# Cross-attention: score operands stacked hi, lo, hi for two heads at a time, by transfers through HBM

**Profile.** The page is one execution under the profiler, slowest core; times in us unless marked ns, Lnnn a source line. Parts: engine busy times, 40 slices in busy tenths (PEclk is TensorE's granted clock), DMA queues, the critical chain, the costliest instruction groups (busy, mean ns, idle before and its releaser), DMA issues. The chain is left out here.

```text
span 1528.5 us, 33838 instructions
## 1 busy us (share of the span) xinstructions
PE 1405.4 (92%) x10594; PEld 1198.0 (78%) x10595; DVE 1047.0 (68%) x2485; ACT 710.9 (47%) x2193; POOL 543.2 (36%) x483
## 2 busy tenths in 40 slices
PE   6999999999947999999999999999999629999997
PEld 5899989999846888888888888888888417777775
DVE  6888988899845777777777777777777313434433
ACT  7888778878713344344344344344444202222221
POOL 2454454545536234334334334324324121212122
PEclk9999999999987999999999999999999759999999
DMA  3212221222123121101111101111110061001000
GB/s 145 50 43 58 66 60 37 64 62 65 33 65 97 52 66 56 52 21 55 53 40 55 53 21 55 53 42 53 53 30 17 9 214 42 30 28 31 31 28 13
DMA packets 74859, 80.13 MB, mean 52 GB/s; under 512 B 43625, under 2 KB 64585, under 8 KB 74282
## 3 DMA queue, kind: packets, MB, share of 16 engines
q1 hardware_dynamic: 69530, 64.71, 15.3%
q0 software_dynamic: 3968, 7.63, 1.7%
q10 hardware_dynamic: 1296, 7.01, 1.3%
HBM read 66.84 MB, written 12.99 MB: 52 GB/s over the span
## 5 line engine op out<-in xcount | busy, mean ns | idle before, releaser
L829 ACT ACTIVATE down<-b_bank 120x300 f32<-120x300 f32 (+3 forms) x384 | 193.7, 504 | 274.2 <-PE b_bank L726 269.9
L970 DVE TENSOR_REDUCE b_neg_max<-b_bank 125x1 f32<-125x361 f32 (+1 forms) x416 | 212.9, 530 | 103.3 <-PE b_bank L708 103.0
L644 POOL TENSOR_TENSOR b_q_hi<-b_qT_hi,b_block_of 96x500 fp32r<-96x500 f32 (+1 forms) x96 | 109.2, 1161 | 443.9 <-DVE b_qT_hi L912 443.9
L331 POOL TENSOR_TENSOR a_diag<-a_probs,a_ident 100x800 f32<-100x800 f32 x64 | 124.9, 1951 | 219.6 <-ACT a_probs L286 215.4
L286 ACT ACTIVATE a_probs<-a_scores,a_neg_max 100x100 f32<-100x100 f32 x512 | 185.6, 366 | 3.9 <-DVE a_share L378 2.1
L1186 PE MATMUL c_bank<-gate_up,c_x_T 128*128 x512 | 158.5, 463 | 0.6 <-ACT c_x_T L1236 0.6
L708 PE MATMUL b_bank<-b_k_hi,b_q_hi 97*125 97x362 f32 (+1 forms) x416 | 142.7, 346 | 2.9 <-DVE b_neg_max L970 1.9
L726 PE MATMUL b_bank<-b_q_hi,b_k_hi 98*120 98x300 f32 (+3 forms) x384 | 142.7, 372 | 0.3
L1186 PEld LDWEIGHTS c_bank<-gate_up,c_x_T 128*128 128x128 f32 x512 | 95.7, 192 | 49.2 <-issue 2.5
L726 PE MATMUL b_bank<-b_q_hi,b_k_lo 98*120 98x300 f32 (+3 forms) x384 | 132.8, 346 | 0.0
L726 PE MATMUL b_bank<-b_q_lo,b_k_hi 98*120 98x300 f32 (+3 forms) x384 | 132.4, 345 | 0.0
(11 more groups left out here) (185 smaller groups left out, 3397.7 us busy)
## 6 DMA issues: line engine op xcount, KB each, us to landing
a_shareT<-shares SPq DMA_DIRECT2D x128, 100.0 KB, 2.9
down<-in_ctxT SPq DMA_DIRECT2D x32, 362.0 KB, 3.0
gate_up<-in_gate_up SPq DMA_DIRECT2D x15, 704.0 KB, 5.5
gate_up<-x SPq DMA_DIRECT2D x64, 100.0 KB
down<-in_down ACTq DMA_DIRECT2D x8, 768.0 KB, 9.2
c_x_tile<-sorted SPq DMA_DIRECT2D x32, 128.5 KB, 2.1
a_x_raw<-in_xT SPq DMA_DIRECT2D x9, 400.0 KB, 4.1
a_x_nat<-in_x SPq DMA_DIRECT2D x8, 400.0 KB
```

What stands on the lines that cost most here:

```text
L331: pool.tensor_tensor(diag[:, c % 2].rearrange("s i b t -> s (i b) t"), probs[:, c % 2].rearrange("s i b t -> s (i b) t"), eye, ALU.mult).t ...
L644: pool.tensor_tensor(cols, raw(q[:, part, :]).unsqueeze(1).to_broadcast([PR, n, S]), block_of[:, h0:h0 + n].unsqueeze(2).to_broadcast([PR, ...
L829: act.activation(probs[0:n, j, col:col + w], exp_ps[e % 2][0:n, 0:w], ACT.Exp).then_inc(exp_done, 1)
L970: dve.tensor_reduce(neg_max[0:w, t:t + 1], stream_ps[t % 3][0:w, 0:S2], AX_X, ALU.max, negate=True).then_inc(max_done, 1)
```

**Old kernel.**

| what | value |
|---|---|
| time, median of 3 runs | 1529.6 us |
| profiled execution: time, span | 1530.35 us, 1528.5 us |
| TensorE busy, share of the span | 1405.4 us, 92% |
| VectorE busy | 1047.0 us, 68% |
| ScalarE busy | 710.9 us, 47% |
| GpSimd busy | 543.2 us, 36% |
| moved by DMA | 80.13 MB, mean 52 GB/s |
| granted TensorE clock, mean | 0.97 |

**Computes.**

```python
scale = d ** (-0.5)                                  # h, d = 16, 16
q = (x @ q_w + q_b).reshape(b, n, h, d)              # b, n = 32, 100
kv = (context @ kv_w + kv_b).reshape(b, s, 2, h, d)  # s = 361
k, v = kv[:, :, 0], kv[:, :, 1]
attn = jnp.einsum('bnhd,bshd->bhns', q, k) * scale
attn = jnp.where(context_mask[:, None, None, :], -jnp.inf, attn)
attn = jax.nn.softmax(attn, axis=-1)
out = jnp.einsum('bhns,bshd->bnhd', attn, v).reshape(b, n, c)
return out @ proj_w + proj_b
```

**Change tried.** The queries (hi, hi, lo) and the keys (hi, lo, hi) of a sequence are written to HBM and read back into stacks. A stack has 99 rows for a pair of heads: 96 rows hold, for each of the 32 features of the pair, three entries beside each other (element by element), then mask, maximum hi and maximum lo. Keys hi and lo leave in one transfer, and the third entry, hi again, leaves in a second transfer from the same tile. One matmul of 99 rows then does what three did, 200 columns wide, two to a tile. The features lie in two parts of 128 rows. The softmax's sums go by DMA to a tile of 64 x 25, are inverted there and come back spread out through HBM. The value bias is folded into the projection's bias; GpSimd splits the context and scales the output. The loop over the sequences is unrolled, and transfers run up to two sequences ahead. The cut diff:

```diff
-PARTS = [(0, 5), (5, 5), (10, 6)]
-PR = 96
-MASK_ROW, MAX_ROW = 96, 97
+PARTS = [(0, 8), (8, 8)]
+PR = 128
+PAIRS = N2 // 2
+STACK = 6 * D2
+MASK_ROW, MAX_ROW, ROWS = STACK, STACK + 1, STACK + 3
...
+            def queries_out(n):
+                if live(n):
+                    sp.wait_ge(q_evac, n + 1)
+                    sp.dma_start(io["queries"][n % 2].rearrange("t r a s -> r t (a s)"),
+                                 raw(q_parts[:, :, :, :]).rearrange("r t a s -> r t (a s)")).then_inc(q_out, 16)
+            def stack_queries(n):
+                if live(n):
+                    sp.wait_ge(q_out, 16 * n + 16)
+                    wait(sp, shifted_ready, 12 * (n - 2))
+                    for h in range(2):
+                        sp.dma_start(raw(q_stack[48 * h:48 * h + 48, n % 3, :, h, :]),
+                                     io["queries"][n % 2].rearrange("t (j h d) a s -> h (d a) (t j) s", j=J, h=2)[h]).then_inc(q_in[n % 3], 16)
+            def keys_out(n, t):
+                if live(n):
+                    sp.wait_ge(k_evac, 2 * n + t + 1)
+                    sp.dma_start(io["keys"][n, t, :, 0:2 * D2, 0:2].rearrange("j r a s -> j r (a s)"),
+                                 raw(k_parts[:, t]).rearrange("r a s -> r (a s)")).then_inc(k_out[t], 16)
+                    sp.dma_start(io["keys"][n, t, :, 0:2 * D2, 2], raw(k_parts[:, t, 0])).then_inc(k_out[t], 16)
+            def stack_keys(n, t):
+                if live(n):
+                    sp.wait_ge(k_out[t], 32 * n + 32)
+                    wait(sp, shifted_ready, 12 * (n - 2))
+                    sp.dma_start(raw(k_stack[0:MASK_ROW + 1, n % 3, J * t:J * t + J, :]),
+                                 io["keys"][n, t].rearrange("j r a s -> (r a) j s")[0:MASK_ROW + 1]).then_inc(k_in[t][n % 3], 16)
...
+            def position(b):                      # SyncE's queue, in this order
+                if b > -2:
+                    load_context(b + 2)
+                load_x1(b + 2)
+                queries_out(b + 1)
+                if live(b) and b % 2 == 0 and b < 2 * (X * KE - 1):
+                    fetch(b)
+                inverses_away(b - 2)
+                keys_out(b + 1, 0)
+                stack_queries(b + 1)
+                inverses_back(b - 2)
+                keys_out(b + 1, 1)
+                stack_keys(b + 1, 0)
+                stack_keys(b + 1, 1)
+                sums_over(b - 1)
...
-            def shifted(b, p, r, j):
...
-                for i, (k, q) in enumerate(passes(k_hi, k_lo, q_hi, q_lo)):
-                    last = pe.matmul(exp_ps[e % 2][0:n, 0:w], k[0:MAX_ROW + 1, p, part, c0:c0 + n],
-                                     q[0:MAX_ROW + 1, p, col:col + w], start=(i == 0), stop=(i == 2))
-                last.then_inc(shifted_ready, 1)
+            def rows(n, t):                       # 16 tiles of 100 x 362
...
+                    pe.matmul(stream_ps[t % 3][0:S, 0:SC], q_stack[0:MASK_ROW + 1, n % 3, t // 2, t % 2, :],
+                              k_stack[0:MASK_ROW + 1, n % 3, t // 2, :], start=True, stop=True).then_inc(score_ready, 1)
+            def shifted(n, e):
...
+                    for i in range(2):
+                        last = pe.matmul(exp_ps[e % 2][0:w, 2 * S * i:2 * S * i + 2 * S], k_stack[:, n % 3, 2 * r + i, c0:c0 + w],
+                                         q_stack[:, n % 3, 2 * r + i, :, :].rearrange("r h s -> r (h s)"), start=True, stop=True)
+                    last.then_inc(shifted_ready, 1)
...
+            def position(b):                      # TensorE, in this order
+                keys(b + 1, 0)
+                for t in range(3):
+                    rows(b, t)
+                for e in range(12):
+                    shifted(b - 1, e)
+                    rows(b, 3 + e)
...
+                    if e == 3:
+                        keys(b + 1, 1)
...
+                    if e in (4, 7, 10):
+                        attend(b - 1, (e - 4) // 3)
...
+                rows(b, 15)
+                project(b - 2)
+                maxima(b)
+                attend(b - 1, 3)
+                values(b + 1, 0)
+                queries(b + 2)
+                values(b + 1, 1)
+                values(b + 1, 2)
...
-            def divide(b):
...
-                dve.reciprocal(inv, misc_ps[:, 0:4 * S]).then_inc(inv_ready, 1)
...
+            def invert(n):
...
+                    dve.reciprocal(inv_sums[:, :], sums[:, :]).then_inc(inv_ready, 1)
```

More of the change, by code:

```diff
@@ L488, in cross_attention @@
[L488 to L493, removed]
+        k_parts, q_parts = sb("b_k_parts", [PR, 2, 2, SC], F32R), sb("b_q_parts", [PR, 2, 3, S], F32R)
@@ L524, in cross_attention, with run, live @@
             "b_x2T_ready", "b_x2T_evac", "b_logits_ready", "b_picked", "b_placed", "b_slot_steps"))
[L526 to L555, removed]
+        def run(position):
+            for b in range(-2, B + 3):
+                position(b)
+        def live(n):
+            return 0 <= n < B
+        early = ((ident[:, :], io["ident"]), (q_raw, io["q_w"]), (q_bias_raw[:, :], io["q_b"]), (k_bias[:, :], io["k_b"]))
+        late = ((wp[:, :, :], io["p_w"]), (earlier, io["earlier"]), (ones, io["ones"][:, 0:S]),
                 (number[:, :], io["number"]), (tally[:, :], io["tally"]), (rank[:, :], io["rank"]), (router[:, :, :], io["router"]))
         passes = lambda hi_a, lo_a, hi_b, lo_b: ((hi_a, hi_b), (lo_a, hi_b), (hi_a, lo_b))
+        VALUES = (1, 2, 0)
         block = ctx.enter_context(nc.Block())
@@ new lines, in sums_over, with inverses_away @@
+            def sums_over(n):
+                if live(n):
+                    sp.wait_ge(o_evac, n + 1)
+                    wait(sp, inv_ready, n)
+                    sp.dma_start(sums[:, :], o_raw[D2:128:32, :].rearrange("q (r c) -> q r c", r=16)).then_inc(sums_in, 16)
+            def inverses_away(n):
+                if live(n):
+                    sp.wait_ge(inv_ready, n + 1)
+                    sp.dma_start(io["inverses"][n % 2].rearrange("q (r c) -> (q r) c", r=16), inv_sums[:, :]).then_inc(inv_out, 16)
@@ L614, in _ @@
                 sp.dma_start(dst, src).then_inc(late_in, 16)
-            load_context(1)
+            sp.wait_ge(set_up, 2)
+            for q in range(4):
+                sp.dma_start(v_bias[32 * q:32 * q + D2, :, D2:D2 + 1],
+                             io["v_b"].rearrange("(a q d o) -> q d a o", a=4, q=4, o=1)[q], allow_slow_non_contiguous=True).then_inc(bias_in, 16)
             sp.wait_ge(mask_made, 2)
-            sp.dma_start(io["mask_f"], mask_f[:, :]).then_inc(mask_out, 16)
+            sp.dma_start(io["keys"][:, :, :, 2 * D2, 0, :].rearrange("n t j s -> n (t j) s"),
+                         mask_f.unsqueeze(1).to_broadcast([B, PAIRS, SC])).then_inc(mask_out, 16)
             sp.wait_ge(mask_out, 16)
-            sp.wait_ge(ones_set, len(ROWS))
-            load_mask(0, 0)
-            run(sp, position)
+            sp.wait_ge(stack_set, 1)
+            sp.wait_ge(ones_set, 2)
+            sp.wait_ge(set_up, 5)
+            run(lambda b: position(b) if b > -2 else None)
             sp.wait_ge(zeros_out, 16)
@@ new lines, in position @@
+            def position(b):
+                if b > -2:
+                    context_lo(b + 2)
+                scale(b - 2)
+                scatter(b - 3)
+                inverse_root(b - 2)
+            pool.memset(v_bias[:, :, :], 0.0).then_inc(set_up, 1)
+            pool.memset(half[:, :], -0.5).then_inc(set_up, 1)
+            context_lo(0)
+            pool.memset(raw(q_stack[0:STACK, :, :, :, :]), 0.0).then_inc(stack_set, 1)
+            pool.memset(v[:, :, :, :, D2:D2 + 1], 1.0).then_inc(set_up, 1)
@@ L658, in _ @@
+            pool.memset(zeros[:, :, :], 0.0).then_inc(set_up, 1)
+            pool.wait_ge(set_up, 4)
+            pool.memset(zeros[:, :, E:E + 1], float(B * S)).then_inc(set_up, 1)
+            pool.wait_ge(set_up, 5)
+            run(position)
         @block.tensor
         def _(pe):
-            first = lambda b: isinstance(b, int) and b == 0
-            def turn_x1(b, p):
-                pe.wait_ge(x1_in[p], 8 * slot(b, p))
-                wait(pe, q_evac, b)
-                for k in range(KE):
-                    last = pe.transpose(front_ps[:, S * k:S * k + S], x1_nat[:, p, 128 * k:128 * k + 128], ident[0:S, 0:S])
-                last.then_inc(x1T_ready, 1)
@@ L669, in front, with turn_x1 @@
-            def front(b, p):
-                pe.wait_ge(c_split, b + 1)
-                wait(pe, max_done, 13 * b)
-                for part in range(3):
+            def turn_x1(n):
+                if live(n):
+                    pe.wait_ge(x1_in[n % 5], 16 * (n // 5) + 16)
+                    wait(pe, k_evac, 2 * n)
+                    for k in range(KE):
+                        last = pe.transpose(front_ps[:, S * k:S * k + S], x1_nat[:, n % 5, 128 * k:128 * k + 128], ident[0:S, 0:S])
+                    last.then_inc(x1T_ready, 1)
@@ new lines, in maxima, with queries @@
```

(229 more changed lines are left out.)

523 lines of the change are left out of this document (184 added, 339 removed).

**Estimate beforehand.** TensorE's own work sets the pace: 22.83 - 5.8 + 1.1 = 18.1 us a sequence; 32 x 4.7 = 150 us saved, 15 given back, 1529.6 - 135 = 1395 us. Range 1330 to 1500 us, 8 in 10.

**Effect.** Run time went up by 95.6%.

The changed kernel takes 2996.2 us (median of four runs, 2990.6 to 2999.2) against 1531.2 us before in the same comparison: ratio 1.956, 95% interval 1.952 to 1.961. The profiled execution takes 2990.63 us, its span is 2988.8 us.

A forecast was written before the change was run, and what follows sets the result against it.

The forecast's parts named there:

- 4 MB a sequence: Keys and queries going to HBM and back: counted as 4 MB a sequence, against 1.1 MB before.
- some 13 us of all engines: DMA time per sequence for the 4 MB, at 48 GB/s for a share of 0.16; TensorE's 17 us stays longer.
- 1.1 us: Cross-attention, per sequence: allowance for waits, added to TensorE's remaining time to give 18.1 us.
- the round trip through HBM: Rival: HBM transfers in one ordered queue end last; at half bandwidth 4 MB take 26 us, kernel 1630 us; slower 0.10.
- TensorE's relief: Cross-attention: TensorE sheds 5.8 us a sequence through fewer and narrower matmuls, leaving 17.0 us.
- narrow matmuls: Second score pass: 24 matmuls of 200 columns at 0.093 us, 2.2 us instead of 6.7 us, saving 4.4 us a sequence.
- longer set-up: Once per kernel: 15 us given back from the 150 us saved over 32 sequences.

The follow-up runs named there:

- the spread version: Changed kernel with the mask in its own tensor, outgoing keys in 128 rows on both sides, read back as 96 rows plus the mask: 1490.9 us, ratio 0.977.

**Why the prediction was wrong.**

**The main cause.** The kernel took 2996 us instead of 1531 us because one transfer form, the read-back of the stacked keys, has 97 rows, and 97 is prime: it runs on a single one of the 16 DMA engines. Two of them a sequence, 776 pieces of 1448 bytes at 59 ns, are 45.8 us of one engine in a period (the time of one sequence) of 67.4 us. TensorE pays for it twice a sequence: about 17.5 us for the read-back itself, and about 22 us for VectorE's maxima, which stand behind a reciprocal whose 6 KB input is issued and lands only behind the read-backs. With the same bytes and pieces read as 96 rows and one row the kernel took 1715.4 us; as 95 and two, 1879.7 us; as 89 (prime again) and eight, 2883.8 us. The Trainium skill, in DMA: Bandwidth & Descriptors, section "Why a DMA increments its semaphore by 16 and not by 1", says that a transfer uses the largest number of engines up to 16 that divides the outermost sizes of both its sides, and names 127 partitions as a case of one; these runs agree, with a share of 0.07 and 24 GB/s during the read-back.

**The step that failed.** The prediction counted 4 MB a sequence and turned them into "some 13 us of all engines, close enough to 17 us to make some waits", for which it allowed 1.1 us. Both numbers were right: 60 GB/s x 67.4 us are 4.0 MB, and a share of 0.19 of 67.4 us is 12.8 us. What failed was to take this work as dealt evenly to 16 engines. A mean share says how much work the engines have together; the time is that of the one that has most. An estimate of its load, by the sizes in the diff and 24.5 GB/s an engine: 45.8 us of read-back; the outgoing keys, 1.11 MB in four slices, about 11.3 us; the inverses, also in four slices, 2.1 us; a sixteenth of the rest, about 6.5 us: together 65.7 us, against the measured 67.4 us. That one and the same engine takes part in all of them is assumed, since no view shows an engine by itself. With the read-back as 96 rows and one, the same sum gives about 23 us against 27.3 us measured; there TensorE waits 6.7 us a sequence for the projection's input, behind the inverses' transfer, so the busiest engine alone does not set the time. That the outgoing keys' slices counted too is shown by the last step: with the mask in a tensor of its own and so 128 rows on both sides of the outgoing keys, the kernel went from 1715.4 us to 1490.9 us.

**The rival that was named.** The prediction gave the round trip through HBM as its strongest way to slower, "at half the bandwidth assumed", 1630 us. The place was right: transfers in one queue ended last. The size was far off, because it took bandwidth as one number for all transfers: it assumed 4 MB in 13 us, about 300 GB/s, and the read-back ran at 24 GB/s. It also gave slower a chance of only 0.10, though the diff shows `[0:MASK_ROW + 1]`, 97 rows, in the largest of the new transfers.

**TensorE's relief.** The claim was that it sheds 5.8 us a sequence, so that 17.0 us of work and 18.1 us with waits remain. In the changed kernel this cannot be seen, since it waits over half the time. With the read-back split and the outgoing keys spread, TensorE is busy 357.9 of 400 us, 18.2 us in a period of 20.4 us (before, 22.4 us in 22.83), and the kernel gains 38 us on before (1529.2 to 1490.9 us). So the direction was right, and the terms were too kind. TensorE's busy time fell by 4.2 us a sequence, not 5.8. Two narrow matmuls take 0.21 to 0.30 us, not 0.19; idle time is about 2 us of a sequence, where 1.1 us was allowed; the first maxima come at 505.5 us instead of 482.0 us, 23.5 us of longer set-up where 15 were allowed. 20.4 instead of 18.1 us a sequence are about 72 us over 32 sequences, and the set-up 8.5 us more, together most of the way from the predicted 1395 us to the 1481.9 us of the profiled execution. Which of the remaining waits costs what, was not tested.

**The third entry.** Writing it with ScalarE and sending all three entries in one transfer, with the 97 rows kept, gave 2975.5 us, 0.7% less. It does not explain the loss.

**What to carry to other kernels.**

Before costing a transfer in bytes, look at the outermost size of each side: the time is that of the busiest DMA engine, and one row more in the same transfer (97 instead of 96, and the last row by itself) made this kernel take 1.75 times as long (2996 against 1715 us). An extra row, such as a mask, belongs in a transfer and a tensor of its own, so that it neither makes the row count prime nor cuts the other side into a few slices. In a profile the mark is a stage in which every engine and the DMA share are low at once, while an issuing instruction of the DMA queue lasts 14 or 23 us instead of about half a microsecond. And when a wait is put down to an engine, look at what that engine itself waited for: here VectorE, named for the longest stall, was waiting for a small transfer behind the large ones. Whether that transfer, sent ahead of the read-backs or through another queue, would have saved a part of the loss was not run.

**What the runs showed of the hardware.**

- The issuing engine is held too. SyncE's instruction for a 6 KB transfer behind two read-backs lasted 23.0 us, against 0.59 us (median) when the read-backs had 96 rows and one, so that transfers which had nothing to do with the keys were late. Why it is held is not shown by the profile.
- The number of engines goes in steps with the divisors: 96 rows and one gave a period of 27.3 us; 95 and two 32.6 us, at a share of 0.32 during the read-back (five of 16 are 0.31); 89 and eight 64.1 us, at 0.07 (one of 16 is 0.06).
- TensorE's granted clock fell with its idle time: 0.50 in the stretch from 1463 to 1478 us after 17.5 us of idling, that is 1.2 GHz, where it was 1.00 before the change. The two narrow matmuls that take 0.21 us in the spread version take 0.37 us there, by the starts in the changed kernel's timeline:

```profile
1463.62 0.57 PE L770 MATMUL b_bank<-b_q_stack,b_k_stack 99*121 99x200 f32 x2
1463.99 0.55 PE L759 MATMUL b_bank<-b_k_stack,b_q_stack 97*100 97x362 f32 x1
```

It is a consequence of the waiting, not its cause: at the same bytes and matmuls it was 0.87, in the stretch from 700 to 1100 us, when the read-back had 96 rows and one.
